# First edge layer of a four-layer graph network: buckets handled singly over five PSUM banks instead of in pairs over two

## The edit

Layer 0 gets a function of its own, `weighted_layer`; `edge_layer` stays for layer 1. Each bucket is a unit on one of five PSUM banks. ACT writes `first` straight from PSUM for 21 of 25 buckets and the whole fp32 message for two (6, 18); DVE writes `second` from PSUM and `first` for 21 and the whole message for two (12, 23). POOL keeps the weight copies and the root. PE adds bucket i-5 after it has gathered bucket i.

```diff
@@ -1142,6 +1142,292 @@
             pool.nop()
 
 
+HALF = [12, 13]
+START = [0, 12]
+LAG = 5
+WHOLE0 = ((6, 18), (12, 23))
+def weighted_layer(nc, m, d):
...
+        SLOTS = 5
+        BY_SCALAR, BY_VECTOR = WHOLE0
+        scale = [sb(f"scale{h}", [128, 13, 1]) for h in range(2)]
+        first = [sb(f"first{i}", [128, F], F32R) for i in range(10)]
+        second = [sb(f"second{i}", [128, F], F32R) for i in range(10)]
+        whole = {i: sb(f"whole{i}", [128, F]) for i in BY_SCALAR + BY_VECTOR}
+        sums = [ctx.enter_context(nc.psum_tensor(f"sums_0_{i}", [P, 512], F32)) for i in range(2)]
+        edge_rows = [ctx.enter_context(nc.psum_tensor(f"edge_rows_0_{i}", [128, 512], F32)) for i in range(SLOTS)]
...
+        turns = [[(0, 6), (6, 6)], [(0, 7), (7, 6)]]
+        fin_at = dict(zip([6, 8, 9, 11, 14], range(fin.parts - 1))) | {18: fin.parts - 1}
...
+            def copy_weights(t, half):
+                i, n = START[half], HALF[half]
+                wait_part(pool, seconds, BY_SCALAR, t, i + n - 1 - TILES)
+                pool.sem_inc(may_copy, 1)
+                wait_part(pool, firsts, BY_VECTOR, t, i + n - 1 - TILES)
+                pool.tensor_copy(scale[half][:, 0:n, 0], m["table"][:, at(t), i:i + n].rearrange("p o n -> p (o n)")
+                                 ).then_inc(weights, 1)
...
+            def edges_onehot(t, half, piece):
+                k, start, stop = [(0, 0, HALF[half]), (1, 0, 7), (1, 7, HALF[half])][piece]
+                n = HALF[half]
+                vec.wait_ge(rows_in[half], 32 * t + 32)
+                if k == 0:
+                    vec.wait_ge(turned, 4 * t + (CREDIT - 2 + 2 * half))
+                    into = from_source[half]
+                else:
+                    vec.wait_ge(gathered, TILES * t + (32 - TILES + START[half] + n))
+                    into = from_target[half]
+                edges = slice(start * RANKS, stop * RANKS)
+                vec.tensor_scalar(into[:, edges], rows[k, half][:, edges], m["row"][0:P, :], None, ALU.is_equal
+                                  ).then_inc(edges_hot, 1)
+            def second_part(t, i, slot):
+                half, b = half_of(i)
+                rows_of = edge_rows[i % SLOTS][:, 0:F]
+                if i in BY_VECTOR:
+                    vec.wait_ge(summed, TILES * t + (33 + i - TILES))
+                    vec.wait_ge(gathered, number(t, i))
+                    vec.tensor_scalar(whole[i][:, :], rows_of, scale[half][:, b, :], None, ALU.mult
+                                      ).then_inc(seconds, 1)
+                else:
+                    wait_part(vec, firsts, BY_VECTOR, t, i)
+                    vec.scalar_tensor_tensor(second[spot(slot, i)][:, :], rows_of, scale[half][:, b, :],
+                                             first[spot(slot, i)][:, :].bitcast(F32), ALU.mult, ALU.subtract
+                                             ).then_inc(seconds, 1)
+            def tile(t, slot, last, more):
+                for i in range(TILES):
+                    half, b = half_of(i)
+                    nxt = following(t, half) if more or half == 0 else None
+                    if b == 0:
+                        vec.wait_ge(weights, CREDIT + 2 * t + half + 1)
+                    if i not in BY_SCALAR:
+                        second_part(t, i, slot)
+                    if nxt and b in (0, 1, 3):
+                        edges_onehot(*nxt, {0: 0, 1: 1, 3: 2}[b])
+                    if last is not None and i in fin_at:
+                        if fin_at[i] == 0:
+                            vec.wait_ge(summed, number(last, TILES - 1))
+                        fin.part(vec, fin_at[i], last, 1 - slot, F)
...
+            def keep_turned(t, half, group):
+                i, n = turns[half][group]
+                i += START[half]
+                act.wait_ge(turned, 4 * t + (CREDIT + 2 * half + group + 1))
+                act.wait_ge(summed, TILES * t + (32 - TILES + i + n))
+                act.copy(to_nodes[:, i:i + n, :], turn[:, 0:n, 0:P]).then_inc(nodes_hot, 1)
+            def first_part(t, i, slot):
+                half, b = half_of(i)
+                act.wait_ge(summed, TILES * t + (33 + i - 10))
+                act.wait_ge(gathered, number(t, i))
+                into = whole[i] if i in BY_SCALAR else first[spot(slot, i)]
+                act.activation(into[:, :], edge_rows[i % SLOTS][:, 0:F], ACT.Copy, scale=scale[half][:, b, :]
+                               ).then_inc(firsts, 1)
+            def tile(t, slot, last, more):
+                for i in range(TILES):
+                    half, b = half_of(i)
+                    nxt = following(t, half) if more or half == 0 else None
+                    if b == 0:
+                        act.wait_ge(weights, CREDIT + 2 * t + half + 1)
+                    if i not in BY_VECTOR:
+                        first_part(t, i, slot)
+                    if nxt and b in (4, 8):
+                        keep_turned(*nxt, 0 if b == 4 else 1)
...
+            def turn_sources(t, half, group):
+                i, n = turns[half][group]
+                pe.wait_ge(edges_hot, CREDIT + 6 * t + 3 * half + 1)
+                pe.wait_ge(nodes_hot, 4 * t + (CREDIT + 2 * half + group))
+                for b in range(n):
+                    last = pe.transpose(turn[:, b, 0:P], from_source[half][:, (i + b) * RANKS:(i + b + 1) * RANKS],
+                                        m["identb"][0:P, 0:P])
+                last.then_inc(turned, 1)
+            def gather(t, i):
+                half, b = half_of(i)
+                if b in (0, 7):
+                    pe.wait_ge(edges_hot, CREDIT + 6 * t + 3 * half + (2 if b == 0 else 3))
+                if (i - SLOTS) % TILES in BY_SCALAR:
+                    wait_part(pe, firsts, BY_VECTOR, t, i - SLOTS)
+                else:
+                    wait_part(pe, seconds, BY_SCALAR, t, i - SLOTS)
+                for part in range(2):
+                    last = pe.matmul(edge_rows[i % SLOTS][:, 0:F], from_target[half][:, b * RANKS:(b + 1) * RANKS],
+                                     m["hs"][:, part, i, :].rearrange("p (h e) -> p h e", e=HX)[:, :, 0:HD],
+                                     start=part == 0, stop=part == 1)
+                last.then_inc(gathered, 1)
+            def add(t, i, slot):
+                half, b = half_of(i)
+                pe.wait_ge(nodes_hot, 4 * t + (CREDIT + 2 * half + (b >= turns[half][1][0]) + 1))
+                if i == 0:
+                    pe.wait_ge(fin.sums_used, CREDIT + t - 1)
+                if i in BY_SCALAR:
+                    wait_part(pe, firsts, BY_VECTOR, t, i)
+                else:
+                    wait_part(pe, seconds, BY_SCALAR, t, i)
+                if i in whole:
+                    last = pe.matmul(sums[slot][:, 0:F], to_nodes[:, i, :].bitcast(F32), whole[i][:, :], start=i == 0,
+                                     stop=i == TILES - 1)
+                else:
+                    for n, message_part in enumerate((first, second)):
+                        last = pe.matmul(sums[slot][:, 0:F], to_nodes[:, i, :], message_part[spot(slot, i)][:, :],
+                                         start=i == 0 and n == 0, stop=i == TILES - 1 and n == 1)
+                last.then_inc(summed, 1)
+            def tile(t, slot, last, more):
+                for i in range(TILES):
+                    half, b = half_of(i)
+                    nxt = following(t, half) if more or half == 0 else None
+                    gather(t, i)
+                    if i >= LAG:
+                        add(t, i - LAG, slot)
+                    elif last is not None:
+                        add(last, TILES + i - LAG, 1 - slot)
+                    if nxt and b in (4, 8):
+                        turn_sources(*nxt, 0 if b == 4 else 1)
...
@@ -1786,7 +2072,7 @@
         load_and_starts(nc, m, d)
         build_table(nc, m, d)
         project(nc, m, 0, 0, split=True)
-        edge_layer(nc, m, d, 0)
+        weighted_layer(nc, m, d)
         project(nc, m, 1, 1, split=True, attn=0)
         attention_inputs(nc, m)
         edge_layer(nc, m, d, 1)
```

More of the change, by code:

```diff
@@ L1142, in _, with sem, sb, part @@
             pool.nop()
+HALF = [12, 13]
[3 more added lines that the diff above has]
+def weighted_layer(nc, m, d):
+    with ExitStack() as ctx:
+        def sem(name):
+            return ctx.enter_context(nc.semaphore(f"{name}_0"))
+        def sb(name, shape, dt=F32):
+            return ctx.enter_context(nc.sbuf_tensor(f"{name}_0", shape, dt))
+        rows_in = [sem(f"rows_in{h}") for h in range(2)]
+        edges_hot = sem("edges_hot")
+        turned = sem("turned")
+        nodes_hot = sem("nodes_hot")
+        weights = sem("weights")
+        gathered = sem("gathered")
+        firsts = sem("firsts")
+        seconds = sem("seconds")
+        summed = sem("summed")
+        may_copy = sem("may_copy")
+        room = 13 * 128 // 2
+        arena = m["arena"]
```

(108 more changed lines are left out.)

## What the kernel has to compute

```python
def _L0_gnn_ref(x, edge_row, edge_col, edge_vals, kernel, bias):
    h = x @ kernel
    msgs = edge_vals[:, None] * h[edge_col]
    agg = jax.ops.segment_sum(msgs, edge_row, num_segments=N)
    return jax.nn.relu(agg + bias)
...
edge_index = jnp.stack([src, dst])
x = _layernorm(x + _L0_gnn_ref(x, src, dst, edge_weight, L0_gnn_kernel, L0_gnn_bias), axis=-1)
```

## Baseline

| what | value |
|---|---|
| time, median of 3 runs | 1927.68 us (1927.23 to 1930.22) |
| profiled execution: its own time / its span | 1927.81 / 1925.7 us |
| mean granted TensorE clock | 0.932 |
| busy: PE, DVE, ACT, POOL | 1474.0, 1347.8, 900.3, 809.7 us |
| gathers (L1578) of the two edge layers | first 292.2 us, last 1278.1 us |
| POOL subtraction (L1313), both layers | 614.7 us in 450 instructions |

### Its profile

How to read it: one execution, slowest core, us unless ns; L and a number is a source line. 1 busy time by engine, 2 the same in 40 slices (tenths; PEclk the granted TensorE clock), 3 DMA queues, 4 the chain that set the end, 5 groups by cost and what they waited for, 6 DMA issues and landing times. The chain is left out here.

```text
span 1925.7 us, 42294 instructions
## 1 busy us (share of the span) xinstructions
PE 1474.0 (77%) x12367; PEld 1316.0 (68%) x12367; DVE 1347.8 (70%) x2597; ACT 900.3 (47%) x1700; POOL 809.7 (42%) x776
## 2 busy tenths in 40 slices
PE   0089868888888887659999999986999989998000
PEld 0045457777777776448898889875999889997000
DVE  3299826767777775858888888865666577776355
ACT  0022245555655654437777777654444444444000
POOL 0200025656665665228878878763000000002284
PEclk9999998999999999869999999997999989999555
DMA  3100002222222220022222222200000000001222
GB/s 109 14 0 0 1 23 109 86 82 86 88 85 81 90 86 25 0 86 92 95 87 93 89 95 90 93 15 1 0 0 0 0 1 0 0 0 33 46 61 66
DMA packets 63469, 96.62 MB, mean 50 GB/s; under 512 B 25879, under 2 KB 37678, under 8 KB 63428
## 3 DMA queue, kind: packets, MB, share of 16 engines
q1 hardware_dynamic: 55028, 92.31, 13.5%
q0 software_dynamic: 4800, 3.59, 0.9%
q10 hardware_dynamic: 3600, 0.23, 0.1%
HBM read 89.25 MB, written 6.82 MB: 50 GB/s over the span
## 5 line engine op out<-in xcount | busy, mean ns | idle before, releaser
L1313 POOL TENSOR_TENSOR second<-message,first 128x520 fp32r<-128x520 f32 (+1 forms) x450 | 614.7, 1380 | 317.9 <-ACT first L1476 315.7
L1578 PE MATMUL edge_rows<-hs,from_target 125*128 125x256 f32 (+1 forms) x2500 | 456.9, 304 | 49.4 <-DVE second L1399 31.2
L1476 ACT CAST first<-message 128x520 fp32r<-128x520 f32 (+1 forms) x450 | 280.4, 624 | 303.9 <-DVE message L1388 187.0
L1578 PEld LDWEIGHTS edge_rows<-hs,from_target 125*128 125x128 f32 x2500 | 351.0, 191 | 82.0 <-DVE second L1399 39.4
L1085 PE MATMUL sums<-hs,kept 125*125 125x260 f32 x2500 | 387.4, 296 | 0.8 <-ACT kept L1111 0.8
L1085 PEld LDWEIGHTS sums<-hs,kept 125*125 125x125 f32 x2500 | 323.1, 188 | 1.1 <-issue 1.1
L1111 ACT CAST kept<-dense 125x500 fp32r<-125x500 f32 (+1 forms) x350 | 186.0, 532 | 233.2 <-PE dense L1074 233.2
L1034 DVE TENSOR_TENSOR arena<-ids,node_pairs 128x1000 bf16<-128x1000 bf16 (+1 forms) x300 | 215.4, 761 | 93.2 <-PE dense L1074 88.2
L1605 PE MATMUL sums<-first,to_nodes 128*125 128x256 f32 (+1 forms) x1000 | 262.7, 284 | 1.8 <-POOL second L1313 1.8
L1605 PE MATMUL sums<-second,to_nodes 128*125 128x256 f32 (+1 forms) x1000 | 260.3, 282 | 0.0
L1382 DVE TENSOR_TENSOR message<-edge_rows,scale 128x520 f32<-128x520 f32 (+1 forms) x325 | 215.4, 672 | 44.9 <-PE edge_rows L1578 41.3
(11 more groups left out here) (176 smaller groups left out, 1952.0 us busy)
## 6 DMA issues: line engine op xcount, KB each, us to landing
arena<-rows_dram SPq DMA_DIRECT2D x100, 406.2 KB
arena<-rows_dram SPq DMA_DIRECT2D x100, 375.0 KB
targets_dram<-hx SPq DMA_DIRECT2D x25, 127.0 KB
x_sb<-in_x SPq DMA_DIRECT2D x1, 3125.0 KB
out_dram<-x_sb SPq DMA_DIRECT2D x5, 625.0 KB
w_sb<-in_w SPq DMA_DIRECT2D x4, 256.0 KB
dst_w<-in_dst ACTq DMA_DIRECT2D x25, 9.0 KB, 1.7
src_w<-in_src SPq DMA_DIRECT2D x25, 9.0 KB, 1.7
```

The source lines that it names most:

```text
L1313: pool.tensor_tensor(second[:, p, 0:wide], message[:, p, 0:wide], first[:, p, 0:wide].bitcast(F32), ALU.subtract).then_inc(seconds, 1)
L1476: act.copy(first[:, p, 0:wide], message[:, p, 0:wide]).then_inc(firsts, 1)
L1578: last = pe.matmul(edge_rows[(PER * slot + u) % 2][:, k, 0:wide], from_target[half][:, (b + k) * RANKS:(b + k + 1) * RANKS], rhs, start=pa ...
```

## On the chip

The kernel now needs 5.0% less time.

The changed kernel took 1831.23 us (median of 4 runs, 1830.62 to 1832.61) against 1927.45 us before (median of 4 runs). The ratio is 0.950, with a 95% interval of 0.9483 to 0.9516: 96 us less. The first edge layer changed and nothing else: PE took up the work of the stage behind it (L508) at 767.76 us before and at 671.26 us after, 96.5 us sooner.

A forecast was written before the change was run, and what follows sets the result against it. It took PE's waits for PSUM buffers as the old limit, then one engine's work: DVE's 14.4 us plus 1.0 for stalls, 15.4 a tile, saving 3.35 x 25 = 84 us, hence 1844 us, range 1823 to 1876.

The forecast's parts named there:

- What limited the kernel before: First edge layer: PE busiest at 42 of 50 us, its idle time mostly waiting for PSUM buffers; 18.75 us a tile.
- the ring: First edge layer: PE waits for a PSUM buffer pair that ACT scales and DVE then reads; two buffers cover nothing.
- The new tile time: Changed first edge layer: one engine's work limits, PE about 14.2 us, DVE about 14.4; with stalls 15.4 us a tile.
- the stall: Changed first edge layer: 1.0 us a tile added to the engines' work for waits left despite five banks.
- 3.4 us for one-hots: DVE's one-hots in a tile of the changed layer, with POOL idle: put at 3.4 us.
- 11.0 us for readings and the finish: DVE in a changed tile: 21 reads at 0.40 us and two at 0.35 are 9.1 us, finish 1.9.
- a chain of 1.5 us: Gather, ACT, DVE for one bucket: about 1.5 us, against 2.9 us that five banks cover.
- the bursts of one-hots: One-hots on DVE reduce the 2.9 us that five banks cover; part of the 1.0 us a tile for stalls.
- the faster one-hots: DVE, one-hots of like size: 1.62 us under a POOL subtraction, 0.61 beside an idle POOL.
- All on the path, later stages unchanged: First edge layer: 3.35 x 25 = 84 us saved, all on the path, since the next layer waits for the last tile.
- The way to the other side: Single-bucket waits on PE, ACT, DVE: at 0.25 us a bucket, tile 20 us or more, kernel about 1960; slower 0.06.
- The four whole buckets: PE in a changed tile: 1.7 us added for four fp32 buckets, within about 14.2 us.

## Afterwards

### Why the prediction was right, and where a term was off

The main cause of the 96 us: buckets are now gathered, scaled and given back one at a time over five PSUM banks, where the kernel before passed pairs over two buffers of two banks, four banks in all, and its engines waited for each other in a ring. Putting the pairs back into the changed kernel, with the other work of ACT and DVE placed between pairs, took 1896.94 us against 1831.23: 66 us of the gain, of which 26 are the fifth bank (1857.03 us with four singles in flight). Taking POOL's subtraction off by itself, with the pairs kept, gave 1925.16 us against 1928.53: 3 us. The remaining 28 us, from 1925.16 to 1896.94, lie in differences of layout that no run separated. These shares hold for steps taken in this order, with POOL's work off first; what its work would cost singles is open (see below on POOL).

- **What limited the kernel before.** The prediction said: PE is the busiest engine at 42 of 50 us, but it waits for PSUM buffers that ACT and DVE still read, and two buffers hide none of that. Right as to the ring, but it called the wait for ACT and then DVE most of PE's idle time, and that was under half. Of 62.2 us that PE's matmuls stood idle in 392.5, they waited 26.4 us for DVE's second reading, 12.1 us for a buffer that ACT alone or DVE alone had still to read, and 20.6 us for a one-hot before the transposes, a wait that the prediction didn't name. With POOL out and pairs kept, the waits of DVE for ACT, of ACT for PE and of PE for DVE stood at 78, 54 and 45 us of 308, and the time hardly moved. The weight loads' wait for DVE's second reading was 36.8 us over 392 us before, 19.5 us over 308 with four singles, and is gone with five.
- **The new tile time.** The prediction took the busiest engine's work for a tile, 14.2 us on PE and 14.4 on DVE, and added 1.0 us for stalls: 15.4 us. Measured: 14.9 us a tile (300 us held 20.15 tiles), with 14.2 busy on DVE (285.69 / 20.15). So DVE's work was put 0.2 us too high and the stall 0.3 us (1.0 for 0.7): the sum of the two, 0.5 x 25 = 12.5 us, is the 13 us by which 1844 lay above 1831. The 14.4 us came so close partly by luck: its 3.4 us for one-hots were 3.8, and its 11.0 us for readings and the finish were what is left, 10.4 (DVE's records overlap, so the split is rough). ACT was put at 12.5 us and measured 12.8 (257.98 / 20.15). PE's work can't be read from its matmul column: that gave 14.6 us a tile with five banks and 295.61 / 18.73 = 15.8 with four, for the same matmuls. Its weight loads gave 14.0 and 14.2. The Trainium skill, "Perfetto Trace Analysis", section "Identifying the Most-Contended Engine", says that the busy share of matmuls is no good measure of how close PE is to its limit, and that the busy share of weight loads is one of two to use instead. By that rule the trace agrees: with four banks instead of five the matmul share stayed at 98%, and that of the weight loads fell from 94 to 89% as the tile grew from 14.9 to 16.0 us.
- **Why the stall was small.** The prediction set a chain of 1.5 us against 2.9 us that five banks cover and feared the bursts of one-hots. They cost little as long as there are five banks. With four banks in flight, a tile was 16.0 us and DVE was busy 14.4 us of it (269.08 / 18.73), so the stall was 1.6 us. The 1.0 us put on five lay between the two.
- **POOL.** The prediction counted the faster one-hots (0.61 us with POOL idle against 1.62 beside it) as part of what makes 14.4 us on DVE possible. The durations were right: the one-hot of 1664 columns took 0.645 us after. Taking POOL's work off the kernel before, with pairs kept, gained 3 us: with pairs DVE had idle time to lose (74% busy). A POOL load of the same size put back beside the changed kernel, where DVE is 95% busy, cost 6.4 us, but it hit few one-hots: they rose from 3.8 to 4.2 us a tile, where the kernel before had 6.0. An estimate for all of it: DVE's 14.2 us a tile with 2.2 us more is 16.4 us, 1.5 us over the measured tile, or 37 us in 25 tiles. So an idle POOL may be a condition for a part of the gain from singles; no run measured that. "SBUF — State Buffer" of the Trainium skill, section "SBUF: two separate sides", says that GpSimd and a VectorE instruction in a two-port mode, or with two SBUF inputs (this only against a GpSimd instruction that reads SBUF), take a shared pair of ports in turn, each for a whole instruction, and that VectorE's own pair waits on nobody. The trace agrees with it, though it doesn't show in which mode a one-hot ran: with POOL loaded the 896-column one-hot took 1.21 us instead of 0.68, and the reading that has one input in PSUM and one in SBUF stayed at 0.47 us.
- **All on the path, later stages unchanged.** Right: the next stage began 96 us sooner and the time fell by 96 us.
- **The way to the other side.** It said that waits for each single bucket might cost 0.25 us a bucket. All the time that DVE stood idle is 0.7 us a tile, 0.03 us a bucket, whatever it waited for.
- **The four whole buckets.** The prediction had them as 1.7 us of PE's work and gave them no gain. With none at all the kernel took 1830.13 us, the same. PE and DVE are nearly even in the changed layer (weight loads 94%, DVE 95%), and a whole bucket only moves work from DVE to PE: without them it was 92 and 99%. The 1.7 us may be too high: at 0.43 us whole and 0.24 us split, both estimates from the spacing of starts, PE should have lost 0.8 us a tile, and its weight loads lost 0.4 (14.0 to 13.7).

### What to carry to other kernels

Where several engines pass one buffer round in a ring and each is under 90% busy, look at the waits of all three before counting any engine's work: here removing 171 us of POOL's work in 300 us gained 3 us, and handing on smaller pieces over one more bank gained 66. Where pieces go in pairs, the other work of an engine has to stand between the pairs: two one-hots, four copies and four parts of the finish a tile behind the first bucket of a pair cost 133 us. With single pieces the same work stood in the same places, and the kernel took 1831.23 us; whether singles would gain from moving it wasn't tried. When the time of a tile comes down to the busy time of two engines at once, moving work between those two gains nothing.

### What the runs showed that I had not expected

- The same pair hand-over took 1896.94 or 2030.29 us, only by where one-hots, copies and the finish stood among the buckets, and 2030 us is 100 us slower than the kernel before.
- The one-hot of 1664 columns took up to 1.62 us beside POOL before (1.19 us on average) and 0.645 us after, and 896 columns took 1.21 us beside POOL's added load; in the same runs ACT's and DVE's readings of PSUM stayed at 0.47 to 0.48 us.
- All runs of the layer had a granted clock of 1.00 in 350 to 650 us, with PE's matmuls busy from 212 to 296 of 300 us.
